# A fused attention and expert kernel: the exponential taken before the transpose, and the batch's scaling work dealt out anew

## Chip, cores and metric

The kernel runs on one core of a Trainium2 chip. The metric is the device time of one execution in microseconds (us). Before the change, three timed runs took 1038.11, 1041.52 and 1040.85 us (median 1040.85). A fourth execution was recorded by the profiler.

## The reference, cut to what matters

Sixteen batches of 256 rows of width 2048 pass a grouped attention (32 heads of 64 share 8 groups of keys and values, and keys and values are the same array `ctx`) and then a mixture of 8 low-rank experts of rank 16.

```python
def attention(q, k, v, mask):          # q = layernorm(x), k = v = ctx
    scores = einsum('bsgrd,btgd->bgrst', q, k) / 8 + mask      # 256 x 256 per head
    probs = softmax(scores, axis=-1)
    return einsum('bgrst,btgd->bsgrd', probs, v)
x = x + attention(layernorm(x), ctx, ctx, mask)
y = layernorm(x)
scores = 8 * softmax(y @ Wr.T + br)
low = einsum('bsd,hrd->bshr', y, A)
x = x + 2 * einsum('bshr,hor,bsh->bso', low, B, scores)
```

## The kernel before, in words

A tile is 128 rows, so a batch has two tiles and there are 32 in all. The kernel is written engine by engine, with every wait given by hand. All engines walk the same grid: tiles `t`, and in each tile 16 slots `k`. A slot handles one pair of heads. For each engine a table (`PE_SLOTS`, `DVE_SLOTS`, `ACT_SLOTS`, `POOL_SLOTS`, `SP_SLOTS`) gives what it does in each slot, in order. An engine runs its list strictly in that order. An entry such as `(2, "KMAX", 0)` is side work for the tile two ahead, part 0; the names in `OF_BATCH` run only where that tile begins a batch.

One pair of heads `n` passes these stations:

- SCORES (TensorE, L361 to L366): two heads' scores for 256 keys each, in two f16 passes with the high and low half of the keys, into one of two PSUM banks. It waits until the masks of the pair two before are done.
- MASK0, MASK1 (VectorE, L486): one head each. A custom operation adds the scaled mask, multiplies by -1 and takes the row minimum (the negative maximum).
- SHIFT (ScalarE, one slot later, L678): Identity on each row block, with the maximum as bias.
- TURN (TensorE, three slots after SCORES, L368): four 128x128 transposes in f32 into a bank.
- EXP (ScalarE, L672): Exp out of that bank into `probs`, in column form, with the batch's scale `exp_scale` from a pointer.
- REST (GpSimd, L743): the part of `probs` that its upper 16 bits do not hold, in f16.
- VALUES (TensorE, six slots after SCORES, L377): twelve products with the high and low halves of the values. A column of ones gives the softmax sums.
- REC, NORM (VectorE): reciprocal of the sums and division, per group.

The side work of a tile: BN1, AG1, LN1, XN1, QH, QL (first layernorm, split of the queries, transposed by DMA as QT), RES (residual), BN2, AG2, LN2 (statistics of the second), XT (16 transposes of x1), LOW (32 products with A and the router, in two parts), R0 to R5 (the router's softmax on VectorE, L532, with REXP on ScalarE between R2 and R3), LT (the transpose of `routed`, then its move by ScalarE), FIN (four products with B, added by VectorE), OUT.

The side work of a batch, done in the even tile two tiles ahead: KMAX (largest absolute value of `ctx_in`), KALL (its spread over partitions by TensorE), KOP 0 to 7 (a power of two and the factors made from it), KOP 8 (the scaled mask, L601), KV 0 (the high half of the values, f16, L610), KV 1 (`ctx_in` scaled in place, L614), VL (GpSimd: the low half, two subtractions, L780), DUP 0 and DUP 1 (VectorE: the high and low halves copied twice side by side, two copies each, L625), KT 0 to 3 (DMA transposes of these into `kT`).

Of the kernel before, what the change touches and what calls it, by code (L numbers as in the profile page):

```python
# [75 lines left out]
]  # L76
ACT_SLOTS = [
    ["EXP", "SHIFT", (-2, "LT", 0)],
    ["EXP", (-1, "XT", 0), "SHIFT"],
    ["EXP", "SHIFT"],  # L80
    ["EXP", "SHIFT", (-1, "XT", 1)],
    ["EXP", "SHIFT"],
    ["EXP", "SHIFT", (1, "XN1", 1)],
    ["EXP", "SHIFT"],
    ["EXP", "SHIFT"],
    ["EXP", (-1, "XT", 2), "SHIFT"],
    [(-1, "XT", 3), "EXP", (1, "QH", 1), "SHIFT"],
    ["EXP", "SHIFT"],
    ["EXP", "SHIFT"],
    ["EXP", "SHIFT"],  # L90
    ["EXP", "SHIFT"],
    [(2, "XN1", 0), "EXP", "SHIFT"],
    ["EXP", (-1, "REXP", 0), "SHIFT", (2, "QH", 0)],
]
POOL_SLOTS = [
    ["REST"],
    ["REST"],
    [(1, "QL", 0), (1, "VL", 0), "REST"],
    ["REST", (1, "QL", 1)],
    ["REST"],  # L100
    [(1, "VL", 1), "REST"],
    ["REST"],
    [(-1, "RES", 2), (-1, "RES", 3), "REST"],
    ["REST", (2, "LN1", 0)],
    ["REST"],
    ["REST", (1, "QL", 2)],
    ["REST", (1, "QL", 3), (0, "RES", 0)],
    ["REST", (-1, "LN2", 0)],
    ["REST"],
    ["REST"],  # L110
    ["REST", (0, "RES", 1)],
]
SP_SLOTS = [
    [(1, "KT", 2)],
    [],
    [],
    [(1, "KT", 3)],
    [(1, "QT", 1)],
    [(-3, "OUT", 0)],
    [],  # L120
    [],
    [(3, "X", 0), (3, "CTX", 0)],
    [(1, "QT", 2)],
    [(1, "QT", 3)],
    [],
    [(2, "QT", 0), (2, "KT", 0)],
    [],
    [(2, "KT", 1)],
    [],
]  # L130
# [704 lines left out]
```

## Time and profile before

| | us |
|---|---|
| timed runs, median (lowest to highest) | 1040.85 (1038.11 to 1041.52) |
| profiled execution, its own time | 1037.61 |
| its span, first to last instruction | 1035.8 |
| TensorE busy (matmul) | 962.7 |
| VectorE busy | 923.4 |
| ScalarE busy | 933.6 |
| GpSimd busy | 934.5 |

TensorE's granted clock is at its full level (1.00) in every stretch read. PE is TensorE, PEld its weight loads, DVE VectorE, ACT ScalarE, POOL GpSimd, SP SyncE, which issues the DMAs. An instruction's duration includes its way through the pipe, so the next one on the engine can start some 0.1 us before it ends; where a price matters, the distance from start to start is used. Matmul ends are modelled, so TensorE's starts are safer than its busy time.

### The profile page before, as it was taken

The page shows a single profiled execution, that of the slowest core. Times are in us where ns is not written, and L with a number is a line of the kernel's source. Part 1 is how long each engine was busy: PE and PEld are TensorE (multiplying, and loading weights), DVE is VectorE, ACT ScalarE, POOL GpSimd, SP SyncE. Part 2 cuts the span into 40 slices and gives each one's busy share as a digit, 9 for nine tenths or more (in the row PEclk, how much of TensorE's full clock was granted, in tenths as well). Part 3 has the DMA queues.
Part 4 walks back from the last instruction along what each step waited for, and adds up shares of the span by engine and source line. Part 5 has one row for each costly group of instructions (what it writes and reads, how often), then busy time and mean ns, then how long its engine had stood idle before and what let it go on. Part 6 is the DMA issues. An engine that isn't in the chain of part 4 may idle for free.

```text
span 1035.8 us, 33871 instructions
## 1 busy us (share of the span) xinstructions
PE 962.7 (93%) x12112; PEld 839.9 (81%) x12112; DVE 923.4 (89%) x3460; ACT 933.6 (90%) x1889; POOL 934.5 (90%) x967
## 2 busy tenths in 40 slices
PE   0889999999999999999999999999999999999996
PEld 0778888888888888888887888888888888888884
DVE  4789989999898999989899898999989899998774
ACT  2799999999999999999998999999999999999982
POOL 3599998999999898999999999899999989899872
PEclk9999999999999999999999999999999999999999
DMA  9536373563927537374662927446383653825312
GB/s 281 128 55 126 70 183 114 101 187 53 215 73 159 139 70 217 53 180 99 152 152 41 211 73 177 121 100 188 52 215 73 159 139 53 230 50 111 114 43 82
DMA packets 219638, 130.45 MB, mean 126 GB/s; under 512 B 206289, under 2 KB 206545, under 8 KB 211153
## 3 DMA queue, kind: packets, MB, share of 16 engines
q1 hardware_dynamic: 219472, 128.29, 51.7%
q8 instruction: 99, 1.62, 0.6%
q14 instruction: 67, 0.54, 0.2%
HBM read 44.37 MB, written 33.55 MB: 75 GB/s over the span
## 4 chain that ended last, share of the span: by engine, by line
PE 76%; DVE 11%; POOL 4%; ACT 4%; issue 3%; DMA 1%; SPq 0%; DVEq 0%; ACTq 0%
PE t_bank L373 18%; PE m_bank L436 11%; PE m_bank L425 9%; PE s_bank L364 9%; PE s_bank L365 9%; PE o_bank L391 5%; PE m_bank L418 5%; PE o_bank L393 5%; PE o_bank L392 5%; ACT scores L682 2%; POOL probs_low L746 2%; DVE v_high L610 2%; DVE scores L494 2%; DVE mask_scaled L601 1%; DVE routed L555 1%
## 5 line engine op out<-in xcount | busy, mean ns | idle before, releaser
L746 POOL TENSOR_TENSOR probs_low<-probs 128x512 f16<-128x512 f32 x512 | 535.4, 1062 | 26.2 <-ACT probs L675 25.3
L682 ACT ACTIVATE scores<-scores,neg_max 128x256 f32<-128x256 f32 x1024 | 464.3, 508 | 0.0
L494 DVE CUSTOM_DVE_ANT_0 scores<-s_bank,mask_scaled 128x256 f32<-128x256 f32 x1024 | 399.3, 413 | 61.1 <-PE s_bank L365 55.9
L675 ACT ACTIVATE probs<-t_bank,exp_scale 128x512 f32<-128x512 f32 x512 | 351.7, 687 | 45.4 <-PE t_bank L373 44.3
L373 PE MATMUL t_bank<-ident,scores 128*128 128x128 f32 x2048 | 311.2, 275 | 4.5 <-ACT scores L682 2.1
L373 PEld LDWEIGHTS t_bank<-ident,scores 128*128 128x128 f32 x2048 | 239.4, 141 | 72.2 <-issue 47.2
L364 PE MATMUL s_bank<-kT,qT 128*128 128x256 f16 x1024 | 252.0, 273 | 21.2 <-DMA kT<-k_twice 18.6
L365 PE MATMUL s_bank<-kT,qT 128*128 128x256 f16 x1024 | 251.9, 273 | 0.0
L391 PE MATMUL o_bank<-v_high,probs 128*128 128x65 f16 x2048 | 237.6, 194 | 6.0 <-DVE x L510 3.3
L392 PE MATMUL o_bank<-v_low,probs 128*128 128x64 f16 x2048 | 238.3, 193 | 0.0
L393 PE MATMUL o_bank<-v_high,probs_low 128*128 128x65 f16 x2048 | 237.9, 193 | 0.0
L391 PEld LDWEIGHTS o_bank<-v_high,probs 128*128 128x128 bf16 x2048 | 192.1, 98 | 10.9 <-issue 6.9
L392 PEld LDWEIGHTS o_bank<-v_low,probs 128*128 128x128 bf16 x2048 | 188.6, 98 | 6.2 <-issue 0.7
L758 POOL TENSOR_TENSOR x<-x,x_in 128x512 f32<-128x512 f32 x128 | 169.3, 1325 | 24.5 <-DVE x L510 24.5
L393 PEld LDWEIGHTS o_bank<-v_high,probs_low 128*128 128x128 f16 x2048 | 189.3, 97 | 0.0
L752 POOL TENSOR_TENSOR q_split<-xn,q_split 128x512 f16<-128x512 f32 x128 | 151.1, 1181 | 9.4 <-ACT q_split L690 9.4
L425 PE MATMUL m_bank<-w_sb,x1T 128*128 128x136 f32 x1024 | 131.6, 282 | 0.8 <-ACT x1T L702 0.8
L436 PE MATMUL m_bank<-b_sb,routedT 128*128 128x512 f32 x256 | 125.9, 595 | 0.4 <-ACT routedT L712 0.4
L425 PEld LDWEIGHTS m_bank<-w_sb,x1T 128*128 128x128 f32 x1024 | 123.0, 190 | 1.3 <-ACT x1T L702 1.0
L364 PEld LDWEIGHTS s_bank<-kT,qT 128*128 128x128 f16 x1024 | 100.4, 98 | 28.2 <-issue 20.6
L510 DVE SCALAR_TENSOR_TENSOR x<-o_bank,v_unscale,recip 128x256 f32<-128x256 f32 x256 | 119.8, 468 | 0.1
L365 PEld LDWEIGHTS s_bank<-kT,qT 128*128 128x128 f16 x1024 | 100.3, 98 | 7.5
(56 smaller groups left out, 1173.0 us busy)
## 6 DMA issues: line engine op xcount, KB each, us to landing
x_in<-in_x SPq DMA_DIRECT2D x32, 1024.0 KB, 6.1
out<-x SPq DMA_DIRECT2D x32, 1024.0 KB, 4.9
ctx_in<-in_ctx SPq DMA_DIRECT2D x16, 512.0 KB, 8.9
qT<-q_split SPq DMA_TRANSPOSE x128, 3.2
b_sb<-in_wb SPq DMA_DIRECT2D x1, 1024.0 KB, 8.5
kT<-k_twice SPq DMA_TRANSPOSE x64, 3.3
mask_in<-in_mask SPq DMA_DIRECT2D x1, 256.0 KB, 6.1
w_sb<-in_wr SPq DMA_DIRECT2D x1, 64.0 KB, 12.7
```

The lines of the kernel that those rows point to most:

```text
L364: pe.matmul(to, q, kT[b % 2][0][:, g, :], start=True, stop=False)
L365: last = pe.matmul(to, q, kT[b % 2][1][:, g, :], start=False, stop=True)
L373: last = pe.transpose(t_bank[n % 2][:, (2 * c + r) * P:(2 * c + r + 1) * P], scores_sb[n % 4][:, r, c * P:(c + 1) * P], ident32[:])
L391: pe.matmul(to, high, v1, start=c == 0, stop=False)
L392: pe.matmul(to[:, 0:HD], high, v_low[b % 2][:, c, g, :], start=False, stop=False)
L393: last = pe.matmul(to, low, v1, start=False, stop=c == TPB - 1)
L425: last = pe.matmul(b[:, 0:ROUTED], x1T[:, c, :], w_sb[:, c, :], start=c == 0, stop=c == DCH - 1)
L436: pe.matmul(b[:], routedT[:], b_sb[:, part * CH:(part + 1) * CH], start=True, stop=True).then_inc(fin_ready, 1)
L494: dve.tensor_tensor_reduce(scores_sb[n % 4][:, r, :], s_bank[n % 2][:, r * SEQ:(r + 1) * SEQ], mask_scaled[t // TPB % 2][:, t % TPB, :], - ...
L675: act.activation(probs[n % RING][:].rearrange("p c r s -> p (c r s)"), t_bank[n % 2][:], ACT.Exp, scale=exp_scale[:, t // TPB % 2:t // TPB ...
L682: last = act.activation(s, s, ACT.Identity, bias=neg_max[:, n % 4, r:r + 1], scale=-1.0)
L746: pool.tensor_tensor(probs_low[n % RING][:].rearrange("p c r s -> p (c r s)"), p, p.bitcast(BF16)[:, 1::2], ALU.subtract).then_inc(rest_re ...
```

## The change

The exponential moves from the column form, after the transpose, to the row form, before it: where SHIFT was, ScalarE now takes Exp with the maximum as bias and a scale of -1, and where EXP was it copies the turned block out of PSUM (MOVE). The batch's scale can then no longer be applied by the exponential. It is applied by VectorE's mask operation, whose multiplier becomes the pointer `neg_scale` in place of the constant -1.0. The scaled mask and the high half of the values are made by ScalarE (KM, KVH). The low half is made by one VectorE operation, (ctx x scale) - high, in place of the scaling in place and GpSimd's two subtractions. All five slot tables are written anew. The core of the diff (unchanged slots of the tables left out):

```diff
-LAG_SHIFT, LAG_T, LAG_EXP, LAG_REST, LAG_PV = 1, 3, 3, 4, 6
+LAG_EXP, LAG_T, LAG_MOVE, LAG_REST, LAG_PV = 1, 3, 3, 4, 6
 PE_SLOTS = [
...
-    ["SCORES", "TURN", "VALUES"],
-    ["SCORES", "TURN", "VALUES", (2, "KALL", 0)],
-    ["SCORES", (-2, "FIN", 2), (-2, "FIN", 3), "TURN", "VALUES", (-1, "XT", 2)],
-    ["SCORES", (-1, "XT", 3), "TURN", "VALUES"],
-    ["SCORES", "TURN", "VALUES", (-1, "LOW", 0)],
-    ["SCORES", "TURN", "VALUES"],
+    ["SCORES", "TURN", (2, "KALL", 0), "VALUES"],
+    ["SCORES", (-2, "FIN", 2), "TURN", "VALUES"],
+    ["SCORES", (-2, "FIN", 3), "TURN", "VALUES"],
+    ["SCORES", "TURN", (-1, "XT", 2), "VALUES", (-1, "XT", 3)],
     ["SCORES", "TURN", "VALUES"],
+    ["SCORES", (-1, "LOW", 0), "TURN", "VALUES"],
...
 DVE_SLOTS = [
-    [(-1, "NORM", 4), (-2, "R", 4), "MASK0", "MASK1", (-2, "R", 5), (-1, "REC", 5)],
+    [(-2, "R", 4), "MASK0", (-2, "R", 5), (-1, "NORM", 4), "MASK1"],
...
-    ["MASK0", "MASK1", (-2, "FIN", 0), (-1, "NORM", 6)],
-    ["MASK0", "MASK1"],
-    [(2, "KMAX", 0), (1, "DUP", 0), (-2, "FIN", 1), "MASK0", "MASK1", (-1, "REC", 7)],
-    [(2, "BN1", 2), (2, "KOP", 0), "MASK0", "MASK1", (-1, "NORM", 7)],
+    ["MASK0", "MASK1", (-1, "BN2", 1), (-2, "FIN", 0), (-1, "NORM", 6)],
+    ["MASK0", "MASK1", (2, "KMAX", 0), (-2, "FIN", 1), (-1, "REC", 7)],
+    [(2, "BN1", 2), "MASK0", "MASK1"],
+    ["MASK0", (2, "KOP", 0), "MASK1", (-1, "NORM", 7)],
...
-    [(2, "KOP", 5), (2, "KOP", 6), (1, "DUP", 1), "MASK0", (2, "KOP", 7), "MASK1"],
-    [(-1, "BN2", 2), (2, "KOP", 8), (2, "KV", 0), "MASK0", (0, "NORM", 1), "MASK1"],
-    [(0, "REC", 2), "MASK0", "MASK1"],
-    ["MASK0", (-1, "BN2", 3), "MASK1", (-1, "AG2", 0), (0, "NORM", 2), (0, "REC", 3)],
-    ["MASK0", (0, "BN2", 0), (-1, "R", 0), "MASK1", (-1, "R", 1)],
-    [(0, "NORM", 3), "MASK0", (-1, "R", 2), "MASK1", (2, "KV", 1), (0, "REC", 4), (-1, "R", 3)],
+    ["MASK0", (2, "AG1", 0), "MASK1", (2, "KOP", 6), (0, "NORM", 1), (1, "DUP", 1)],
+    ["MASK0", (-1, "BN2", 2), "MASK1", (2, "KOP", 7)],
+    [(-1, "BN2", 3), (0, "REC", 2), "MASK0", "MASK1", (-1, "AG2", 0), (0, "NORM", 2)],
+    ["MASK0", "MASK1", (0, "BN2", 0)],
+    [(2, "KV", 0), "MASK0", (0, "REC", 3), (-1, "R", 0), "MASK1", (-1, "R", 1), (0, "NORM", 3), (-1, "R", 2)],
+    ["MASK0", "MASK1", (-1, "R", 3), (2, "DUP", 0), (0, "REC", 4)],
 ACT_SLOTS = [
-    ["EXP", "SHIFT", (-2, "LT", 0)],
-    ["EXP", (-1, "XT", 0), "SHIFT"],
+    ["MOVE", "EXP"],
+    ["MOVE", (-2, "LT", 0), "EXP", (-1, "XT", 0)],
...
+    ["MOVE", "EXP", (2, "KVH", 0)],
+    ["MOVE", "EXP", (2, "KM", 0)],
...
 SP_SLOTS = [
...
-    [(1, "KT", 3)],
     [(1, "QT", 1)],
+    [(3, "CTX", 0)],
+    [],
+    [(3, "X", 0)],
+    [],
+    [],
+    [(1, "QT", 2), (2, "KT", 0), (2, "KT", 1), (1, "QT", 3)],
     [(-3, "OUT", 0)],
...
-    [(3, "X", 0), (3, "CTX", 0)],
...
             def turn(n):
-                wait_for(pe, shifted, n + 1)
+                wait_for(pe, exp_done, n + 1)
...
                 dve.tensor_tensor_reduce(
                     scores_sb[n % 4][:, r, :], s_bank[n % 2][:, r * SEQ:(r + 1) * SEQ],
-                    mask_scaled[t // TPB % 2][:, t % TPB, :], -1.0, BIG, ALU.add, ALU.min,
+                    mask_scaled[t // TPB % 2][:, t % TPB, :], neg_scale[:, t // TPB % 2:t // TPB % 2 + 1], BIG, ALU.add, ALU.min,
                     neg_max[:, n % 4, r:r + 1]).then_inc(masked, 1)
...
+            def values_low(b):
+                dve.wait_ge(v_high_ready, b + 1)
+                dve.wait_ge(k_step, K_STEPS * b + 6)
+                dve.scalar_tensor_tensor(v_low[b % 2][:], ctx_in[:].rearrange("p c (g d) -> p c g d", g=NG), ctx_pow[:, 2:3],
+                                         v_high[b % 2][:, :, :, 0:HD], ALU.mult, ALU.subtract).then_inc(k_step, 1)
...
-            def exponentiate(t, n):
+            def exponentiate(n):
+                for r in range(2):
+                    wait_for(act, masked, 2 * n + r + 1)
+                    p = scores_sb[n % 4][:, r, :]
+                    last = act.activation(p, p, ACT.Exp, bias=neg_max[:, n % 4, r:r + 1], scale=-1.0)
+                last.then_inc(exp_done, 1)
+
+            def probs_move(n):
                 wait_for(act, turned, n + 1)
                 wait_for(act, pv_done, n - RING + 1)
-                act.activation(probs[n % RING][:].rearrange("p c r s -> p (c r s)"), t_bank[n % 2][:], ACT.Exp,
-                               scale=exp_scale[:, t // TPB % 2:t // TPB % 2 + 1]).then_inc(probs_ready, 1)
...
+                act.copy(probs[n % RING][:].rearrange("p c r s -> p (c r s)"), t_bank[n % 2][:]).then_inc(probs_ready, 1)
...
+            def values_high(b):
+                act.wait_ge(k_step, K_STEPS * b + 6)
+                wait_for(act, pv_done, (b - 1) * TPB * SLOTS)
+                act.activation(v_high[b % 2][:, :, :, 0:HD], ctx_in[:].rearrange("p c (g d) -> p c g d", g=NG), ACT.Copy,
+                               scale=ctx_pow[:, 2:3]).then_inc(v_high_ready, 1)
+
+            def mask_scale(b):
+                act.wait_ge(k_step, K_STEPS * b + 9)
+                wait_for(act, masked, (b - 1) * TPB * NH)
+                wait_for(act, mask_loaded, 16 if b == 0 else 0)
+                act.activation(mask_scaled[b % 2][:], mask_in[:], ACT.Copy, scale=ctx_pow[:, 3:4]).then_inc(mask_ready, 1)
...
-            def values_low(b, c):
-                pool.wait_ge(k_step, K_STEPS * b + 12)
-                pool.tensor_tensor(v_low[b % 2][:, c, :, :], ctx_in[:, c, :].rearrange("p (g d) -> p g d", g=NG),
-                                   v_high[b % 2][:, c, :, 0:HD], ALU.subtract).then_inc(v_ready, 1)
```

## Rows read from the trace of the kernel before

**Rows 1.** Busy us (and instructions) of each engine in one two-tile period: PE, PEld, DVE, ACT, POOL.
```profile
414.21:475.70 61.49, 59.51 (x757) 52.15 (x757) 57.48 (x217) 58.25 (x120) 58.38 (x61) 1.00 0.52 131
```

**Rows 2.** Timeline of TensorE: start us, duration us, instruction [idle before <- releaser].
```profile
27.44 0.37 PE L364 MATMUL s_bank<-kT,qT 128*128 128x256 f16 x1 [18.55 <-DMA kT<-k_twice]
...
419.79 2.02 PE L425 MATMUL m_bank<-w_sb,x1T 128*128 128x136 f32 x16
421.64 0.60 PE L373 MATMUL t_bank<-ident,scores 128*128 128x128 f32 x4
...
422.44 0.27 PE L364 MATMUL s_bank<-kT,qT 128*128 128x256 f16 x1
...
424.91 0.27 PE L364 MATMUL s_bank<-kT,qT 128*128 128x256 f16 x1
...
428.03 0.30 PE L431 MATMUL m_bank<-ident,routed 128*128 128x128 f32 x1 [1.55 <-DVE routed L555]
```

**Rows 3.** Timeline of VectorE around the end of the even tile.
```profile
414.13 1.18 DVE L601 TENSOR_SCALAR mask_scaled<-mask_in,ctx_pow 128x512 f32<-128x512 f32 x1
...
416.80 0.41 DVE L494 CUSTOM_DVE_ANT_0 scores<-s_bank,mask_scaled 128x256 f32<-128x256 f32 x1
...
417.14 0.47 DVE L510 SCALAR_TENSOR_TENSOR x<-o_bank,v_unscale,recip 128x256 f32<-128x256 f32 x1
417.54 0.41 DVE L494 CUSTOM_DVE_ANT_0 scores<-s_bank,mask_scaled 128x256 f32<-128x256 f32 x1
...
421.84 0.36 DVE L539 SCALAR_TENSOR_TENSOR low_sb<-w_neg_sums,ln_mv,m_bank 128x136 f32<-128x136 f32 x1 [0.20 <-PE m_bank L425]
...
424.15 1.45 DVE L614 TENSOR_SCALAR ctx_in<-ctx_in,ctx_pow 128x1024 f32<-128x1024 f32 x1
...
426.93 0.95 DVE L555 SCALAR_TENSOR_TENSOR routed<-low_sb,gate_scale,gates 128x128 f32<-128x128 f32 x1
...
434.95 1.71 DVE L625 COPY k_twice<-v_high 128x1024 f16<-128x1024 f16 x2
```

**Rows 4.** Waits in that period: engine, line, waited for: us in total, times, longest.
```profile
DVE scores L494 <- PE s_bank L365: 2.1, 3, 1.5
...
PEld t_bank L373 <- ACT scores L682: 1.1, 4, 0.4
...
PE o_bank L391 <- DVE x L510: 0.2, 1, 0.2
```

**Rows 5.** Groups of the whole span: count, busy us, mean ns of one, idle before.
```profile
L746 POOL TENSOR_TENSOR probs_low<-probs 128x512 f16<-128x512 f32 x512 | 535.4, 1062 | 26.2 <-ACT probs L675 25.3
L682 ACT ACTIVATE scores<-scores,neg_max 128x256 f32<-128x256 f32 x1024 | 464.3, 508 | 0.0
...
L675 ACT ACTIVATE probs<-t_bank,exp_scale 128x512 f32<-128x512 f32 x512 | 351.7, 687 | 45.4 <-PE t_bank L373 44.3
...
L565 DVE SCALAR_TENSOR_TENSOR x<-m_bank,x 128x512 f32<-128x512 f32 x128 | 85.6, 669 | 7.0 <-PE m_bank L436 5.5
...
L702 ACT COPY x1T<-m_bank 128x512 f32<-128x512 f32 x128 | 74.8, 585 | 9.9 <-PE m_bank L418 7.6
...
L780 POOL TENSOR_TENSOR v_low<-ctx_in,v_high 128x512 f16<-128x512 f32 x32 | 38.3, 1196 | 0.0
```

**Rows 6.** Logits step of the last two tiles: duration ns min/median/max.
```profile
L547 DVE SCALAR_TENSOR_TENSOR logits<-low_sb,ln_scale,br_sb x2: 227/506/786, 1006.6 to 1024.3; 128x8 f32<-128x8 f32 x2
```

**Rows 7.** Two VectorE operations of one element: constant factor, pointer factor (ns min/median/max).
```profile
L589 DVE TENSOR_SCALAR ctx_pow<-ctx_pow x15: 147/148/151, 45.3 to 905.3; 128x1 f32<-128x1 f32 x15
...
L552 DVE TENSOR_SCALAR gate_scale<-gate_rec,ln_scale x30: 202/205/206, 87.1 to 979.8; 128x1 f32<-128x1 f32 x30
```

**Rows 8.** Timeline of SyncE's DMA issues in the head.
```profile
16.50 1.37 SPq L308 DMA_TRANSPOSE qT<-q_split  x1
17.92 7.37 SPq L316 DMA_TRANSPOSE kT<-k_twice  x4
```

**Rows 9.** Loads of `x_in` (line 295) from 414 to 538 us.
```profile
DMA to landing us min/median/max: 4.8/6.3/8.9
```

More of the change, by code:

```diff
@@ L87 @@
[L87 to L93, printed above, removed]
+    ["MOVE", "EXP"],
+    ["MOVE", (-2, "LT", 0), "EXP", (-1, "XT", 0)],
+    ["MOVE", (1, "QH", 0), "EXP", (-1, "XT", 1)],
+    ["MOVE", "EXP"],
+    ["MOVE", "EXP", (1, "XN1", 1)],
+    ["MOVE", "EXP"],
+    ["MOVE", "EXP"],
+    ["MOVE", "EXP"],
+    [(1, "QH", 1), "MOVE", "EXP", (-1, "XT", 2)],
@@ L94 @@
+    [(-1, "XT", 3), "MOVE", "EXP"],
+    ["MOVE", "EXP", (2, "KVH", 0)],
+    ["MOVE", "EXP", (2, "KM", 0)],
+    ["MOVE", "EXP"],
+    ["MOVE", (2, "XN1", 0), "EXP"],
+    ["MOVE", "EXP"],
+    [(-1, "REXP", 0), "MOVE", "EXP"],
 ]
 POOL_SLOTS = [
+    [(-1, "RES", 1), "REST"],
     ["REST"],
     ["REST"],
[L98 to L108, printed above, removed]
+    ["REST", (1, "QL", 0)],
+    [(-1, "RES", 2), "REST", (1, "QL", 1)],
     ["REST"],
     ["REST"],
-    ["REST", (0, "RES", 1)],
+    ["REST", (-1, "RES", 3)],
+    ["REST"],
+    [(1, "QL", 2), "REST"],
+    ["REST", (2, "LN1", 0)],
+    ["REST", (0, "RES", 0)],
+    [(1, "QL", 3), "REST"],
+    [(-1, "LN2", 0), "REST"],
+    ["REST"],
+    ["REST"],
 ]
 SP_SLOTS = [
-    [(1, "KT", 2)],
+    [(1, "KT", 3)],
@@ L115 @@
     [],
     [],
-    [(1, "KT", 3)],
     [(1, "QT", 1)],
+    [(3, "CTX", 0)],
[4 more added lines that the diff above has]
+    [(1, "QT", 2), (2, "KT", 0), (2, "KT", 1), (1, "QT", 3)],
     [(-3, "OUT", 0)],
     [],
+    [(2, "QT", 0)],
     [],
-    [(3, "X", 0), (3, "CTX", 0)],
[L123 to L128, printed above, removed]
+    [(2, "KT", 2)],
     [],
 ]
-OF_BATCH = ("KT", "KMAX", "KOP", "KV", "DUP", "KALL", "VL", "CTX")
+OF_BATCH = ("KT", "KMAX", "KOP", "KV", "DUP", "KALL", "KVH", "KM", "CTX")
@@ L249, in build @@
         masked = sem("masked")
[L250 removed]
+        exp_done = sem("exp_done")
         turned = sem("turned")
@@ L649, in side @@
                 elif task == "KV":
-                    values_scaled(t // TPB, part)
+                    values_low(t // TPB)
                 else:
@@ L671, in _ @@
         def _(act):
-            def exponentiate(t, n):
+            def exponentiate(n):
[5 more added lines that the diff above has]
+            def probs_move(n):
                 wait_for(act, turned, n + 1)
                 wait_for(act, pv_done, n - RING + 1)
-                act.activation(probs[n % RING][:].rearrange("p c r s -> p (c r s)"), t_bank[n % 2][:], ACT.Exp,
-                               scale=exp_scale[:, t // TPB % 2:t // TPB % 2 + 1]).then_inc(probs_ready, 1)
-            def shift(n):
-                for r in range(2):
-                    wait_for(act, masked, 2 * n + r + 1)
-                    s = scores_sb[n % 4][:, r, :]
-                    last = act.activation(s, s, ACT.Identity, bias=neg_max[:, n % 4, r:r + 1], scale=-1.0)
-                last.then_inc(shifted, 1)
+                act.copy(probs[n % RING][:].rearrange("p c r s -> p (c r s)"), t_bank[n % 2][:]).then_inc(probs_ready, 1)
             def q_high(t, half):
@@ L727, in slot @@
                 te, _, ne = pair(t, k, LAG_EXP)
-                ts, _, ns = pair(t, k, LAG_SHIFT)
+                tm, _, nm = pair(t, k, LAG_MOVE)
                 for entry in ACT_SLOTS[k]:
@@ L731, in slot @@
                         if present(te):
-                            exponentiate(te, ne)
-                    elif entry == "SHIFT":
-                        if present(ts):
-                            shift(ns)
+                            exponentiate(ne)
+                    elif entry == "MOVE":
+                        if present(tm):
+                            probs_move(nm)
                     elif side_tile(t, entry) is not None:
@@ L789, in side @@
                     ln_root(t, 0)
-                elif task == "LN2":
+                else:
                     ln_root(t, 1)
-                else:
-                    values_low(t // TPB, part)
             def slot(t, k):
```

65 lines of the change are left out of this document (23 added, 42 removed), and 1 row of the table DVE_SLOTS.

## Prediction

> **What bounds the kernel now.** I began with busy time by stretch. Two tiles (one batch) repeat every 61.49 us; in one such period TensorE is busy for 59.51 us, GpSimd for 58.38, ScalarE for 58.25, VectorE for 57.48 [rows 1]. Four engines are nearly full and TensorE is the fullest: its 1.98 us of idle time, and starts that are stretched without counting as idle, are all that the steady part can win.
>
> Then TensorE's own order of time. One wait holds most of the idle time: the turn of `routed` (LT) starts at 428.03 after 1.55 us of nothing, released by VectorE's line 555 [rows 2]. The second part of LOW ends where the next TURN starts, at 421.64, so LT comes 6.39 us after it, and TensorE had work for some 4.7 of these. VectorE's order [rows 3] shows why: R0 of the router starts at 421.84, R5 at 426.93, and between them stand two NORMs, five masks and the scaling of `ctx_in` (line 614, 1.45 us). That scaling comes in even tiles alone, and only their chain is so late. Last the waits of the period by pair of engines: ScalarE holds TensorE's turns for 1.1 us, VectorE holds VALUES for 0.2; VectorE itself waits 2.1 us for scores [rows 4]. GpSimd, 95% busy, holds TensorE nowhere in this period.
>
> So the pace is TensorE's work plus a few waits for VectorE and ScalarE.
>
> **The change part by part.**
>
> *ScalarE.* The shift on rows (Identity, bias from a pointer, 508 ns) becomes Exp in that form. No row shows Exp on rows of 256. Exp on 512 elements from PSUM with a pointer operand takes 687 ns, a plain copy of that form 585 [rows 5]; the 102 ns may be the function's or the pointer's. Bounds for the row Exp: 0 or 102 ns dearer. I take 0, since the pointer is there before and after. The move out of PSUM takes the copy's price: 32 x 0.10 = 3.2 us less per batch. Added are the high values, 1024 elements, at most two of these copies, 1.17; and the mask, 512 elements, at most the 0.69 of the Exp of that size. Net at least -1.3 us per batch. (At the dear end 64 x 0.10 = 6.4 us come on top, and ScalarE would pass TensorE.) The saving stands where the wait arises, in the pass from a turn to the next row operation. ScalarE's LT, which waits for TensorE's, moves from slot 0 to slot 1, with one row operation less behind it: of 1.1 us I take -0.9 (0 to -1.1).
>
> *GpSimd.* Two subtractions of 1.20 us per batch go [rows 5]. In the steady part nobody waits for it: 0. In the first tiles, where it is behind, -2 us once (0 to -2.4).
>
> *VectorE.* Out go scaled mask and high values (2.67 us from 414.13 to the next mask at 416.80) and the scaling in place (1.45) [rows 3]: about 4.0 us per batch, with their overlaps. In comes one SCALAR_TENSOR_TENSOR of 1024 elements. On 512 it takes 0.67 us [rows 5]; twice that, with the 0.15 of an almost empty operation [rows 7] counted once, is 1.2. It reads two tensors from SBUF. Such operations vary: the logits step, 8 elements wide, takes 227 ns at best and 786 at worst [rows 6], its input being no larger. So the price is 1.2 us at least, at most 1.2 plus one whole subtraction on GpSimd, 1.06 [rows 5], that is 2.3; I take 1.65.
>
> The page "SBUF — State Buffer" of the Trainium skill, section "Who interferes with whom", names the cause: a VectorE operation with two SBUF inputs and a GpSimd operation that reads SBUF shut each other out for a whole instruction. The spread of the logits step agrees; by the rule the full 2.3 is the value to use.
>
> The mask operation changes too: its scale was the constant -1.0 and is now a pointer. Two TENSOR_SCALARs of one element show what that can cost: constant 148 ns, pointer 205 [rows 7]. I take +0.06 us on each of 64 masks, 3.8 us per batch (bounds 0, if the load of the scalar hides behind the instruction before, and 3.8). VectorE then needs 57.5 - 4.0 + 1.65 + 3.8 = 59.0 us per batch: more than before.
>
> *LT of the even tile.* Between R0 and R5 the scaling (1.45) goes, and the copies of the high keys (DUP 0, two in 1.71 us [rows 3]) come; a NORM (0.40 to the next start) and a mask (0.34) move behind R5, four masks get 0.06 dearer: 1.71 - 1.45 - 0.74 + 0.24 = -0.24. Three things take that back: router steps R1 and R5 read two SBUF tensors too and now follow closer on each other (0 to 0.4), and the new operation stands ahead of R0. Adding up its slots 12 and 13, VectorE reaches it 0.7 us after TensorE begins slot 14; with a mask and a reciprocal behind it R0 can start after 2.4 to 3.5 us, where LOW ends after 2.3 (0.44 of scores, 1.85 of LOW from 419.79 to 421.64 [rows 2]) and R0 began 0.2 later. Delay 0 to 1.0. In all -0.24 to +1.2; I take +0.5.
>
> *LT of the odd tile.* Neither DUP 0 nor the new operation there, and a NORM and a mask go behind R5: -0.2.
>
> *KALL moves up,* from the end of slot 7 to the middle of slot 6, and its maximum from slot 6 to the end of slot 5. At 1.24 us a slot (two in 422.44 to 424.91 [rows 2]) and with the side work of each, TensorE reaches KALL 11.0 us into the even tile. VectorE with masks at 0.40 us has the maximum at 11.6 (11.0 with the old masks). TensorE would wait with VALUES and the next scores behind it: +0.5 (0 to 0.7).
>
> *VALUES:* the 2.67 us block in slot 11 is gone: -0.2.
>
> *SyncE.* `ctx_in` goes ahead of `x_in`, the store behind both. `x_in` was issued behind the store, which has twice the bytes of `ctx_in`, and landed 4.8 to 8.9 us after issue [rows 9]. The keys' transposes ahead of it wait for DUP 1, which now stands behind the masks of slot 10, so it is issued some 1.5 us later; but its reader is a slot later and less is ahead of it: 0. The store now waits behind the transposes too, and its buffer is needed half a tile later: 0.
>
> *The head.* TensorE's first scores wait until 27.44 for `kT` [rows 2]. SyncE issues transposes from 16.50 on, and four of the keys from 17.92 take 7.37 us, some 2 more than four times the 1.37 of one [rows 8]; they wait for GpSimd's low half. Without that: -2 us (0 to -2).
>
> *Sum.* Per batch -0.9 + 0.5 - 0.2 + 0.5 - 0.2 = -0.3, over some 14 batches that load a next one -4 us; with -2 and -2, -8 us. The profiled execution took 1037.6 us (span 1035.8), 3 less than the median of the timed runs, 1040.9. From the one 1029.6 follows, from the other 1033. I say **1031**.
>
> **The rivals.**
>
> *The pointer costs nothing.* VectorE needs 55.2 us, KALL waits 0.1 and LT 0.25 less: -0.95 x 14 - 4 = -17: 1021; and 1010 if the new operation never meets GpSimd (another 0.8 x 14). For it: a pipeline could hide the load. Against: 148 and 205 ns.
>
> *No change.* By the rule of the two SBUF inputs, the new operation takes 2.3 us, all of the 0.65 added lands in LT's wait: 14 x 0.65 = 9 more: 1040. For it: GpSimd has little idle time; against: it gets 2.4 us freer.
>
> *VectorE becomes the bound: slower.* It idles 61.49 - 57.48 = 4.0 us per batch, 2.1 of it for scores [rows 1, 4]. At 59.0 us of work a period of 61.2 leaves 2.2. If the 4.0 are forced by LOW and the router chain, the period is 63.0: 1.5 x 14 - 4 = +17: 1056. It decides from 2.5 us of forced idle time on. For it: most of VectorE's K work still falls into the even tile; against: its wait for scores shrinks by itself as it falls behind.
>
> **How the numbers follow.** The forecast has 0.40 (its own range 1022 to 1037), the free pointer 0.22, no change 0.18, VectorE as the bound 0.20. Less than 0.3% (3 us) can't be told from none. Faster: 0.40 + 0.22 + 0.01 of the third = 0.63; same 0.17; slower 0.20. The range, 1009 to 1050, takes in the free pointer with its lower end and the nearer half of the last rival.
>
> **What would show it.** Masks at 0.47 us on average if the pointer costs, at 0.41 if not; row Exp at 0.51, the move at 0.59; the new operation between 1.2 and 2.3; LT's wait still there, once per batch and over 1.5 us, and a new one at KALL; first scores near 25.4 us; VectorE at 59 us per period. I am wrong if LT's wait is gone, if the masks cost what they did, or if Exp on rows is dearer than Identity and ScalarE comes onto the path.

## The result, and the profile after

The changed kernel takes **1025.68 us** (median of 6 runs, 1023.46 to 1026.92); the kernel before, measured beside it, 1039.01. The ratio is 0.9868, with a 95% interval of 0.9848 to 0.9888: 1.3% faster. The forecast was 1031, so direction and place are right, but the gain is 13 us where I summed 8, and several terms are not the ones I named.

The profiled execution after took 1023.46 us (span 1021.6), before 1037.61 (span 1035.8): 14.2 us less. Where they lie is seen from one repeating event, the second part of LOW of an odd tile, which returns every two tiles. First the stretches of the kernel after (start:end, length, then busy us of PE, PEld, DVE, ACT, POOL): one period, and the 13 periods from one such event to another.

```profile
409.19:470.02 60.83, 58.98 (x758) 51.85 (x757) 58.35 (x215) 56.77 (x121) 56.13 (x59) 1.00 0.57 132
141.71:932.48 790.77, 766.71 (x9817) 673.95 (x9817) 760.30 (x2783) 738.11 (x1561) 729.75 (x755) 1.00 0.55 132
```

The same 13 periods of the kernel before:

```profile
143.39:944.68 801.29, 774.40 (x9817) 678.12 (x9817) 748.68 (x2809) 757.27 (x1535) 759.00 (x781) 1.00 0.55 130
```

Up to the first event the gain is 143.39 - 141.71 = 1.7 us; over 13 periods 801.29 - 790.77 = 10.5, or 0.81 a period (61.64 to 60.83); behind them 1035.8 - 944.68 = 91.1 became 89.1, another 2.0. ScalarE lost 1.5 us of work a period and GpSimd 2.3, VectorE gained 0.9: it is at 58.35 of 60.83 us in the period shown. TensorE's instructions are the same, yet it is busy 0.6 us less per period: distances from start to start that do not count as idle have become shorter.

The mean of the 13 hides one thing. Two of the periods before take 62.47 and 62.46 us, the other eleven 61.47 to 61.53; after, all 13 take 60.81 to 60.86. So a usual period gained 0.65 us, and 2 of the 10.5 us are the two long ones. In both of them the copies of DUP 0, 1.71 us in a usual period, take 0.9 us longer: a subtraction of GpSimd begins with them, where in a usual period it begins 0.13 us later and the first copy passes. One of the long periods (stretch), its copies and that subtraction, which is VL, one of the two that the change removes:

```profile
512.14:574.61 62.47, 59.87 (x758) 52.24 (x757) 58.35 (x218) 58.28 (x119) 58.39 (x61) 1.00 0.56 121
...
558.01 2.60 DVE L625 COPY k_twice<-v_high 128x1024 f16<-128x1024 f16 x2
...
558.02 1.12 POOL L780 TENSOR_TENSOR v_low<-ctx_in,v_high 128x512 f16<-128x512 f32 x1
```

The last section shows how such an encounter works.

TensorE's timeline after, to be held against [rows 2]:

```profile
27.76 0.37 PE L365 MATMUL s_bank<-kT,qT 128*128 128x256 f16 x1 [18.70 <-DMA kT<-k_twice]
...
416.44 0.60 PE L374 MATMUL t_bank<-ident,scores 128*128 128x128 f32 x4
...
423.06 0.30 PE L432 MATMUL m_bank<-ident,routed 128*128 128x128 f32 x1 [1.62 <-DVE routed L556]
...
461.36 0.29 PE L413 MATMUL m_bank<-ident,ctx_max 128*128 128x128 f32 x1 [0.23 <-DVE ctx_max L571]
```

The first scores start no earlier (27.76, before 27.44). LT of the even tile still waits, 1.62 us for 1.55 before. KALL waits now, but 0.23 us.

VectorE's timeline after, around the head's first values and the even tile's router chain, against [rows 3]:

```profile
11.37 1.28 DVE L604 SCALAR_TENSOR_TENSOR v_low<-ctx_in,ctx_pow,v_high 128x1024 f16<-128x1024 f32 x1 [0.19 <-ACT v_high L692]
12.58 0.75 DVE L616 COPY k_twice<-v_high 128x1024 f16<-128x1024 f16 x2
...
415.05 1.43 DVE L604 SCALAR_TENSOR_TENSOR v_low<-ctx_in,ctx_pow,v_high 128x1024 f16<-128x1024 f32 x1
...
416.90 0.32 DVE L540 SCALAR_TENSOR_TENSOR low_sb<-w_neg_sums,ln_mv,m_bank 128x136 f32<-128x136 f32 x1
...
419.67 2.20 DVE L616 COPY k_twice<-v_high 128x1024 f16<-128x1024 f16 x2
...
422.38 0.53 DVE L556 SCALAR_TENSOR_TENSOR routed<-low_sb,gate_scale,gates 128x128 f32<-128x128 f32 x1
...
450.65 1.29 DVE L556 SCALAR_TENSOR_TENSOR routed<-low_sb,gate_scale,gates 128x128 f32<-128x128 f32 x1
```

From R0 to R5 it is 422.38 - 416.90 = 5.48 us, before 5.09: the scaling is gone from between them, and the copies of DUP 0 (2.20 us there) have taken its place. R0 starts 0.46 us behind the TURN that follows LOW (416.44), before 0.20.

The waits of the period after (engine, line, waited for: us in total, times, longest), against [rows 4]:

```profile
PE m_bank L432 <- DVE routed L556: 1.6, 1, 1.6
...
PEld t_bank L374 <- ACT scores L667: 0.7, 3, 0.3
DVE scores L495 <- PE s_bank L366: 0.7, 2, 0.4
...
PE m_bank L413 <- DVE ctx_max L571: 0.2, 1, 0.2
```

ScalarE holds the turns for 0.7 us (1.1 before), VALUES no longer waits for VectorE, and VectorE waits 0.7 us for scores where it waited 2.1.

The groups of the whole span after (count, busy us, mean ns of one, idle before), against [rows 5, 6]:

```profile
L667 ACT ACTIVATE scores<-scores,neg_max 128x256 f32<-128x256 f32 x1024 | 471.1, 517 | 5.9 <-DVE neg_max L495 5.9
L495 DVE CUSTOM_DVE_ANT_0 scores<-s_bank,mask_scaled,neg_scale 128x256 f32<-128x256 f32 x1024 | 452.0, 468 | 31.1 <-PE s_bank L366 30.7
...
L673 ACT COPY probs<-t_bank 128x512 f32<-128x512 f32 x512 | 300.4, 587 | 38.1 <-PE t_bank L374 37.4
...
L556 DVE SCALAR_TENSOR_TENSOR routed<-low_sb,gate_scale,gates 128x128 f32<-128x128 f32 x32 | 28.8, 901 | 0.1
...
L604 DVE SCALAR_TENSOR_TENSOR v_low<-ctx_in,ctx_pow,v_high 128x1024 f16<-128x1024 f32 x16 | 22.8, 1423 | 0.2 <-ACT v_high L692 0.2
...
L616 DVE COPY k_twice<-v_low 128x1024 f16<-128x1024 f16 x32 | 18.2, 609 | 0.0
...
L548 DVE SCALAR_TENSOR_TENSOR logits<-low_sb,ln_scale,br_sb 128x8 f32<-128x8 f32 x32 | 13.6, 425 | 0.0
```

Exp on rows costs 517 ns (Identity 508), the move 587, a mask 468 (413 before, as e1 below has it again), the new operation 1.42 us.

### The profile page after: what moved, and what is told of

Read it like the earlier page. It is cut to its first block, busy times and chain, and to the rows that moved or that the text cites. A ratio compares the mean times of both kernels' runs of the same rounds, so it can differ in the third digit from the quotient of the medians.

```text
span 1021.6 us, 33855 instructions
## 1 busy us (share of the span) xinstructions
PE 952.1 (93%) x12112; PEld 834.2 (82%) x12112; DVE 940.3 (92%) x3428; ACT 910.6 (89%) x1921; POOL 899.1 (88%) x935
## 3 DMA queue, kind: packets, MB, share of 16 engines
q8 instruction: 99, 1.62, 0.7%
## 4 chain that ended last, share of the span: by engine, by line
PE 67%; DVE 22%; issue 6%; POOL 2%; ACT 2%; DMA 1%; SPq 0%; DVEq 0%; ACTq 0%
PE t_bank L374 16%; PE m_bank L426 9%; PE m_bank L437 8%; PE s_bank L365 8%; PE s_bank L366 8%; DVE scores L495 7%; PE m_bank L419 4%; PE o_bank L392 4%; PE o_bank L394 4%; PE o_bank L393 4%; DVE k_twice L616 2%; DVE ln_stats L523 2%; DVE v_low L604 2%; DVE x L511 2%; DVE ctx_max L571 2%
## 5 line engine op out<-in xcount | busy, mean ns | idle before, releaser
L495 DVE CUSTOM_DVE_ANT_0 scores<-s_bank,mask_scaled,neg_scale 128x256 f32<-128x256 f32 x1024 | 452.0, 468 | 31.1 <-PE s_bank L366 30.7
L667 ACT ACTIVATE scores<-scores,neg_max 128x256 f32<-128x256 f32 x1024 | 471.1, 517 | 5.9 <-DVE neg_max L495 5.9
L673 ACT COPY probs<-t_bank 128x512 f32<-128x512 f32 x512 | 300.4, 587 | 38.1 <-PE t_bank L374 37.4
L365 PE MATMUL s_bank<-kT,qT 128*128 128x256 f16 x1024 | 252.3, 273 | 20.5 <-DMA kT<-k_twice 18.7
L764 POOL TENSOR_TENSOR x<-x,x_in 128x512 f32<-128x512 f32 x128 | 166.4, 1300 | 21.2 <-DVE x L511 21.2
L758 POOL TENSOR_TENSOR q_split<-xn,q_split 128x512 f16<-128x512 f32 x128 | 149.0, 1165 | 12.3 <-ACT q_split L680 12.3
L437 PE MATMUL m_bank<-b_sb,routedT 128*128 128x512 f32 x256 | 130.9, 595 | 0.4 <-ACT routedT L714 0.4
L426 PE MATMUL m_bank<-w_sb,x1T 128*128 128x136 f32 x1024 | 129.1, 279 | 0.8 <-ACT x1T L704 0.8
```

The lines of the kernel that those rows point to most:

```text
L365: pe.matmul(to, q, kT[b % 2][0][:, g, :], start=True, stop=False)
L426: last = pe.matmul(b[:, 0:ROUTED], x1T[:, c, :], w_sb[:, c, :], start=c == 0, stop=c == DCH - 1)
L437: pe.matmul(b[:], routedT[:], b_sb[:, part * CH:(part + 1) * CH], start=True, stop=True).then_inc(fin_ready, 1)
L495: dve.tensor_tensor_reduce(scores_sb[n % 4][:, r, :], s_bank[n % 2][:, r * SEQ:(r + 1) * SEQ], mask_scaled[t // TPB % 2][:, t % TPB, :], n ...
L667: last = act.activation(p, p, ACT.Exp, bias=neg_max[:, n % 4, r:r + 1], scale=-1.0)
L673: act.copy(probs[n % RING][:].rearrange("p c r s -> p (c r s)"), t_bank[n % 2][:]).then_inc(probs_ready, 1)
```

## The experiments

Twelve kernels ran. Each ratio is against the kernel before as measured beside it (1039.0 beside the change, 1037.3 to 1038.0 beside the others). Differences between rows are therefore good to about 2 us, and the period is the safer measure: the mean over the same 13 periods as above, from each kernel's own trace, and behind it the middle one of the 13. For the kernel before they are 61.64 and 61.48.

| run | edit | us | ratio (95%) | period us: mean, middle |
|---|---|---|---|---|
| after | | 1025.7 | 0.9868 (0.9848 to 0.9888) | 60.83, 60.83 |
| e1_mask_const | constant mask multiplier | 1017.7 | 0.9819 (0.9804 to 0.9833) | 60.38, 60.36 |
| e7_before_pointer | before, multiplier by pointer | 1056.4 | 1.0181 (1.0166 to 1.0197) | 62.92, 62.92 |
| e4_old_tables | new operations, old order | 1033.0 | 0.9960 (0.9945 to 0.9975) | 61.30, 61.10 |
| e3_move_slow | move at the old price | 1030.0 | 0.9937 (0.9920 to 0.9954) | 61.08, 61.08 |
| e2_dup_late | DUP 0 out of the router chain | 1020.9 | 0.9842 (0.9827 to 0.9857) | 60.21, 60.20 |
| e5_pool_load | GpSimd's load put back | 1042.0 | 1.0042 (1.0027 to 1.0056) | 61.89, 61.78 |
| e9_pool_load_mid | the same, from the second batch | 1034.7 | 0.9964 (0.9952 to 0.9977) | 61.34, 61.31 |
| e10_before_small_low | before, GpSimd's low half cut | 1034.2 | 0.9968 (0.9958 to 0.9977) | 61.52, 61.50 |
| e6_late_weights | `b_sb` loaded behind the first keys | 1021.8 | 0.9847 (0.9833 to 0.9862) | 60.84, 60.82 |
| e8_q_scale | no pointer, nothing left out | 1016.8 | 0.9810 (0.9790 to 0.9830) | 60.36, 60.35 |
| e11_q_scale_dup | e8 with DUP 0 late | 999.9 | 0.9636 (0.9621 to 0.9650) | 58.83, 58.83 |
| e12_all_three | e11 with `b_sb` late | 998.4 | 0.9625 (0.9609 to 0.9641) | 58.82, 58.82 |

**What does the pointer cost?** In e1 the mask operation takes a constant; each batch's own factor is left out of it.

```diff
-  mask_scaled[...], neg_scale[:, t // TPB % 2:t // TPB % 2 + 1], BIG, ALU.add, ALU.min,
+  mask_scaled[...], -2.0 ** -21, BIG, ALU.add, ALU.min,
```

> The changed kernel with a constant multiplier in the mask operation again (-2^-21 in place of the batch's own factor, so a batch whose power of two is another gets other scores). Theory: the pointer costs 0.06 us on each mask, 3.8 us of VectorE per batch, and about 0.5 us of it is on the path through the maximum for KALL and through LT: masks back at 413 ns, TensorE's wait for KALL near 0, LT's wait 0.2 us shorter, 1025.7 - 14 x 0.6 = about 1017. Rival, VectorE sets the pace as a whole: all 3.8 us per batch show, 14 x 3.8 = 53 us less, bounded by TensorE's work to about 985. Rival, VectorE is hidden: 1025.

The period of e1, and its LT of the even tile, from the stretches and TensorE's timeline:

```profile
410.96:471.30 60.34, 58.66 (x757) 51.78 (x756) 55.77 (x215) 56.73 (x121) 56.04 (x59) 1.00 0.58 133
```

```profile
419.44 0.30 PE L432 MATMUL m_bank<-ident,routed 128*128 128x128 f32 x1 [1.63 <-DVE routed L556]
```

The mask is back at 413 ns, VectorE has 2.6 us less to do per period, and the kernel gains 8 us (5 by the ratios, 0.47 in the middle period). But LT's wait stands unchanged at 1.63 us: it does not follow from how full VectorE is as a whole. In e7 the kernel before gets the pointer alone, with the same value of -1.0.

```diff
-  mask_scaled[...], -1.0, BIG, ALU.add, ALU.min,
+  mask_scaled[...], minus_ones[:, 0:1], BIG, ALU.add, ALU.min,
```

> The kernel before with one edit: the mask's multiplier -1.0 read through a pointer. Theory: masks go from 413 to about 470 ns, VectorE needs 3.5 us more per batch, of which the even tile's LT and the block of slot 11 show some 0.4 to 0.8: 1037 + 14 x 0.6 = 1043 to 1050. Rival, VectorE is off the path here: 1037. Rival, VectorE is near the bound here already: over 1055.

It costs 18.7 us there, over twice as much. In 12 of its periods (stretch of the trace) VectorE is busy for 726 of 755 us and is the fullest engine, TensorE for 721:

```profile
143.94:898.94 755.00, 721.33 (x9063) 627.98 (x9062) 726.19 (x2594) 701.34 (x1417) 701.76 (x721) 1.00 0.53 127
```

That is the rival "VectorE becomes the bound", in the kernel before: VectorE's work per period grows by 3.0 us (57.5 to 60.5), 1.6 of them fit into the 4.0 us that it idled, 2.4 (28.8 / 12) stay idle, and the period grows by the other 1.4.

**Order or operations?** e4 runs the new operations in the old order of slots (the tables of all five queues put back, KVH and KM in slots 10 and 11 of ScalarE; GpSimd without VL). A few of its lines:

```diff
-    [(2, "KV", 0), "MASK0", (0, "REC", 3), (-1, "R", 0), "MASK1", (-1, "R", 1), (0, "NORM", 3), (-1, "R", 2)],
-    ["MASK0", "MASK1", (-1, "R", 3), (2, "DUP", 0), (0, "REC", 4)],
+    ["MASK0", (0, "BN2", 0), (-1, "R", 0), "MASK1", (-1, "R", 1)],
+    [(0, "NORM", 3), "MASK0", (-1, "R", 2), "MASK1", (2, "KV", 0), (0, "REC", 4), (-1, "R", 3)],
...
+    ["MOVE", "EXP", (-2, "LT", 0)],
```

> The changed kernel's operations in the old slot tables: exponential and move stand where shift and exponential stood, the scaled mask and the high values on ScalarE in slots 11 and 10, the new low-half operation where the scaling in place stood (last slot of the even tile), GpSimd's subtractions gone. Theory: the operations give the gain and the new order gives a part of it back at KALL: LT waits about 1.7 us as before, KALL does not wait, 1020 to 1028. Rival, the new order is what gained: 1035 to 1040.

1033.0: my theory, by which the new order gives gain back, falls. How the gain divides depends on the measure. By the ratios the operations alone are worth 0.4% (4 us) and the order the remaining 0.9% (9 us). By the middle period the operations bring 0.38 us (61.48 to 61.10) and the order 0.27 (to 60.83). Part of the difference lies in stretches of e4 in which TensorE's granted clock is lower (its third last column below), as it is in no period of the traces before and after. One period, 8 us out of it, and the end:

```profile
753.34:816.09 62.75, 60.94 (x757) 53.50 (x756) 56.97 (x216) 57.10 (x122) 56.23 (x59) 0.97 0.52 127
790.00:798.00 8.00, 6.42 (x66) 5.60 (x63) 6.72 (x26) 6.13 (x15) 7.39 (x8) 0.79 0.18 35
967.90:1030.54 62.64, 52.72 (x581) 42.68 (x579) 41.39 (x143) 33.05 (x79) 34.70 (x37) 0.95 0.18 70
```

In the 8 us TensorE had first idled for 1.58 us at LT; a mean of 0.79 means that part of them ran at 1.2 GHz instead of 2.4. Besides, the new operation takes 1.76 us on average in e4, 1.42 after the change: the order also sets what it costs. In e4 VectorE waits for scores for 3.5 us per period, after the change for 0.7.

**What is the cheaper move worth?** In e3 ScalarE's move out of PSUM is Identity with a pointer scale of 1.0.

```diff
-  act.copy(probs[...], t_bank[n % 2][:])
+  act.activation(probs[...], t_bank[n % 2][:], ACT.Identity, scale=one[:])
```

> The changed kernel with the move out of PSUM at the price of the old Exp of that form: Identity with a scale of 1.0 from a pointer, in place of a copy. Theory: the cheaper move is worth the ScalarE waits that went, 0.3 to 0.9 us per batch: 687 ns each, 1030 to 1038. Rival, ScalarE is off the path and its relief gave nothing: 1026. It also tells whether the 102 ns between the old Exp and a copy are the pointer's: if Identity with a pointer takes 687 ns they are, at 585 they are the function's.

The group of this line, in the span of e3:

```profile
L676 ACT ACTIVATE probs<-t_bank,one 128x512 f32<-128x512 f32 x512 | 354.3, 692 | 21.1 <-PE t_bank L375 20.8
```

692 ns: the 102 ns between Exp and copy in [rows 5] were the pointer's, not the function's. (The mask's scaling on ScalarE agrees: 722 ns with a pointer, 615 the one time that e8 below does it with a constant.) Of the 0.105 x 32 = 3.4 us per batch 0.25 us reach the period; in all it is 4.4 us, 7 by the ratios.

**Does DUP 0 hold LT?** e2 moves the copies of the high keys from slot 15 to slot 5 of the next tile, and the transposes of the keys behind them.

```diff
-    ["MASK0", "MASK1", (2, "KMAX", 0), (-2, "FIN", 1), (-1, "REC", 7)],
+    ["MASK0", "MASK1", (2, "KMAX", 0), (1, "DUP", 0), (-2, "FIN", 1), (-1, "REC", 7)],
...
-    ["MASK0", "MASK1", (-1, "R", 3), (2, "DUP", 0), (0, "REC", 4)],
+    ["MASK0", "MASK1", (-1, "R", 3), (0, "REC", 4)],
```

> The changed kernel with the copies of the high keys (DUP 0) moved from the last slot of the even tile, ahead of R4 and R5, to slot 5 of the odd tile, and the four key transposes moved behind them in the DMA queue. Theory: DUP 0 is what makes LT wait 1.6 us in the even tile: the wait goes, 14 x 1.6 = 22 us less, about 1003. Rival, VectorE is the bound as a whole and the same work is only late elsewhere: 1020 to 1026, with new waits of TensorE for masks. Rival, the keys come too late: a wait for kT at the start of a batch, slower than 1026.

The waits of a period of e2:

```profile
PE s_bank L365 <- DVE neg_max L495: 0.6, 1, 0.6
...
PE m_bank L432 <- DVE routed L556: 0.3, 1, 0.3
```

LT's 1.6 us are gone, 0.3 stay; TensorE now waits for a mask as well, and the period falls by 0.62. Besides, the head gets later by 3.8 us (first scores at 31.58), since the first keys are copied later too. VectorE, at 58.6 of 60.2 us, passes the wait on.

**Does GpSimd's relief count?** e5 and e9 give GpSimd two subtractions per batch back, on data that nobody uses, behind QL 0 as before. That is now slots 3 and 6 where the kernel before had 2 and 5, so the load is put back but not its old place. In e5 they read `b_sb`.

```diff
-    ["REST", (1, "QL", 0)],
+    ["REST", (1, "QL", 0), (1, "VL", 0)],
...
+            def extra(c):
+                pool.wait_ge(weights_loaded, 64)
+                pool.tensor_tensor(spare[:, c, :], b_sb[...], b_sb[...], ALU.subtract)
```

> The changed kernel with GpSimd's two subtractions per batch put back as spare work of the same shape in the slots where the old kernel had them (slots 3 and 6 of the odd tile); their result is used by nobody. Theory: GpSimd's relief is worth up to 2 us in the first tiles and nothing after: 1025.7 to 1028. Rival, the relief carries the gain (GpSimd feeds VALUES and shares its SBUF port with VectorE's two-input operations): 1030 to 1037.

The 16.4 us that e5 loses say little: in the head GpSimd waited 3.9 us for that load. e9 reads the mask instead and begins with the second batch.

```diff
+            def extra(b, c):
+                if b:
+                    pool.wait_ge(mask_loaded, 16)
+                    pool.tensor_tensor(spare[:, c, :], m, m, ALU.subtract)
```

> As e5, but the spare subtractions read the mask, which is loaded early, and are left out for the first batch, so that the head is that of the changed kernel. Theory after e5: GpSimd's late QL holds ScalarE's XN1 and with it the exponentials, 0.9 us per batch in the steady part: 1025.7 + 13 x 0.9 = about 1037. Rival, what e5 lost was its head, which waited for a late load: 1026 to 1029.

9.0 us slower than the change. In the profiled executions it is 11.6 us: 3.2 ahead of the first event, 6.6 over the 13 periods (0.51 each) and 1.8 behind them, where TensorE's granted clock is lower as well (0.95 in the last 61.6 us, 0.99 in the last 60.1 of the change). Ahead of the first event TensorE waits for GpSimd itself, 3.1 us (1.1 after the change, 2.7 before it): the second batch's subtractions fall into the second tile. The three lines are of before, after and e9:

```profile
PE o_bank L391 <- POOL probs_low L746: 2.7, 5, 0.8
...
PE o_bank L392 <- POOL probs_low L752: 1.1, 1, 1.1
...
PE o_bank L394 <- POOL probs_low L754: 3.1, 4, 1.1
```

In the steady part no wait of TensorE for GpSimd has grown. What has grown in a period of e9 (451.45 to 512.76) is two waits for VectorE, LT by 0.3 us, now in the odd tile too, and KALL by 0.2, together the 0.5 of the period:

```profile
PE m_bank L434 <- DVE routed L558: 1.9, 2, 1.6
...
PE m_bank L415 <- DVE ctx_max L573: 0.4, 1, 0.4
```

VectorE's groups have grown as well, in the span of e9 (against L616, L556 and L548 after):

```profile
L558 DVE SCALAR_TENSOR_TENSOR routed<-low_sb,gate_scale,gates 128x128 f32<-128x128 f32 x32 | 30.7, 959 | 0.1
...
L618 DVE COPY k_twice<-v_low 128x1024 f16<-128x1024 f16 x32 | 25.8, 846 | 0.0
...
L550 DVE SCALAR_TENSOR_TENSOR logits<-low_sb,ln_scale,br_sb 128x8 f32<-128x8 f32 x32 | 19.6, 612 | 0.0
```

Low keys 609 to 846 ns, logits 425 to 612, `routed` 901 to 959: 7.6 + 6.0 + 1.9 = 15.5 us more on VectorE, about one per batch, for work that is the same. So GpSimd's load reaches TensorE through VectorE: the two waits say so here, and the two long periods of the kernel before say it again. ScalarE's wait for GpSimd before `xn` grew too, from 4.5 to 11.2 us, and its share was not separated.

e10 takes the load from the kernel before: its low half is cut to one element per instruction and otherwise left at zero.

```diff
-  pool.tensor_tensor(v_low[b % 2][:, c, :, :], ctx_in[...], v_high[b % 2][:, c, :, 0:HD], ALU.subtract)
+  pool.tensor_tensor(v_low[b % 2][:, c, 0:1, 0:1], ctx_in[...][:, 0:1, 0:1], v_high[b % 2][:, c, 0:1, 0:1], ALU.subtract)
```

> The kernel before with GpSimd's two subtractions per batch cut down to one element each (the low half of the values and keys is zero but for that). Theory after e5: GpSimd's relief is worth 0.5 to 0.9 us per batch here too, 1037.7 - 14 x 0.7 = 1025 to 1031, and 1 or 2 us in the head. Rival, it counts only under the new tables: 1036 to 1038.

3.9 us; in the profiled execution 1.7 us up to the first event and 0.12 per period. The 0.12 is the two long periods of the kernel before, which are gone (the longest is 61.68 now); the middle period is unchanged (61.48 and 61.50). In the old order the relief is worth nothing in a usual period: the copies of the high keys get shorter (920 to 601 ns), those of the low keys (413 to 678) and `routed` (731 to 1023) longer.

**What holds the head?** e6 loads the 1 MB of `b_sb` behind the transposes of the first tile, with a semaphore of its own for its first reader.

```diff
-            sp.dma_start(b_sb[:], wb).then_inc(weights_loaded, 16)
...
+                if (t, k) == (0, 0):
+                    sp.dma_start(b_sb[:], wb).then_inc(b_loaded, 16)
```

> The changed kernel with the 1 MB load of b_sb issued after the first transposes instead of before them, and a semaphore of its own. Theory: in the head the first two key transposes take 4.76 us in place of 2.7 because they queue behind this load, and that, not GpSimd's low half, is what holds the first scores at 27.8 us: first scores at 22 to 24 us, 3 to 5 us less, 1021 to 1023. Rival, the keys' chain through VectorE and ScalarE holds them: first scores stay at 27 to 28, 1025.

SyncE's issues in the head of the kernel after:

```profile
12.88 3.30 SPq L328 DMA_DIRECT2D b_sb<-in_wb  x1
...
16.69 4.76 SPq L317 DMA_TRANSPOSE kT<-k_twice  x2
```

and of e6, with its first scores:

```profile
16.21 2.74 SPq L318 DMA_TRANSPOSE kT<-k_twice  x2
```

```profile
25.38 0.37 PE L367 MATMUL s_bank<-kT,qT 128*128 128x256 f16 x1 [16.32 <-DMA kT<-k_twice]
```

Without the load ahead of them the first two transposes take 2.74 us instead of 4.76, and the scores start 2.4 us earlier: that load held the keys, not GpSimd. The kernel gains 3.9 us by the medians and 2 by the ratios. I had expected the scores earlier still.

**A kernel that beats both.** e8 removes the pointer without leaving anything out: the factor goes into the scale of the queries' layernorm, the mask is scaled once for all batches, and the mask operation gets a constant.

```diff
-  mask_scaled[b % 2][:, t % TPB, :], neg_scale[...], BIG, ALU.add, ALU.min,
+  mask_scaled[:, t % TPB, :], -2.0 ** -23, BIG, ALU.add, ALU.min,
...
-  pool.tensor_scalar(ln_var[which][:], var, EPS, (Q_SCALE ** -2, 1.0)[which], ALU.add,
+  pool.tensor_scalar(ln_var[which][:], var, EPS, (q_inv[:, b % 2:b % 2 + 1], 1.0)[which], ALU.add,
```

> The changed kernel with the batch's power of two put into the layernorm's scale of the queries (one constant of GpSimd's LN1 becomes a pointer), so that the mask operation has a constant again and the mask is scaled once for all batches. Nothing is left out. Theory: as the constant mask of e1, with 0.6 us of ScalarE per batch less: 1015 to 1018. Rival, the added wait of LN1 for the factor makes the queries late: 1025 or more.

1016.8 (one of its four runs took 1021.2). e11 adds the late DUP 0 of e2, with the keys' transposes in slots 3 and 9 where e2 has 6 and 9, and ahead of those of the queries; e12 adds the late `b_sb` of e6.

> The kernel of e8 (the factor in the queries' scale, masks with a constant) with the copies of the high keys moved out of LT's chain as in e2, and their four transposes behind the next batch's first query transpose, so that the head is less late than in e2. Theory: with 3.8 us less on VectorE the wait for LT is not paid elsewhere: 1016.8 - 14 x 1.4 + 1 to 2 in the head = 998 to 1003. Rival, the 1.6 us wait is only exchanged for masks as in e2: 1010 to 1013.

> The kernel of e11 with the late load of b_sb of e6. Theory: its 4 us in the head add to e11: 994 to 999. Rival, the head's gain is eaten by the keys' transposes, which are later here: as e11.

A period of e11:

```profile
401.41:460.30 58.89, 58.61 (x758) 51.84 (x757) 54.44 (x215) 56.32 (x121) 56.43 (x59) 1.00 0.54 137
```

TensorE is busy for 58.61 of 58.89 us. Each step alone shortened the period by 0.63 us (e2) or 0.48 (e8), both together by 2.00 (26 us in all): one takes away the chain, the other the load, and each had been hidden behind the other. What the other place of the transposes adds to this was not run alone. e12 gets only 1.5 us from the late `b_sb`; its first keys are copied late, and its first scores start at 29.10, 1.1 us ahead of e11's. It is the best version: 998.4 us, 3.75% under the kernel before.

## Why the prediction was right or wrong

**Right.** Faster, within the range. Most of the signs named ahead are in the profile: the pointer costs 55 ns a mask (0.06 forecast), so the rival of the free pointer is out (e1 gives its price: 1017.7 where I had 1021); Exp on rows costs 9 ns more than Identity did; the move takes the copy's price; VectorE went to 58.4 us per period (59.0); LT's wait stayed, since DUP 0 came into the scaling's place (e2); KALL waits, VALUES no longer does.

**Sizes of the terms, in the period shown.** ScalarE -0.9: its wait in the turns fell by 0.4, and e3 shows that a saving of 3.4 us of work brings 0.25. LT of the even tile +0.5: the wait grew by 0.07. R0 came 0.26 us later behind LOW, which is the low part of the delay that I allowed for the new operation, and the chain to R5 became 0.39 longer, but `routed` itself took 0.53 us instead of 0.95. LT of the odd tile -0.2: 0, no row shows a wait there before or after. KALL +0.5: +0.23. VALUES -0.2: the 0.2 are gone. The new operation 1.65: 1.42. The waits add up to -0.3, as forecast, but that is luck, since each is of another size. The period shown fell by 0.66 (61.49 to 60.83): the rest is not in waits that a row names. TensorE's idle time fell by 0.13 in it, its busy time by 0.53.

**The step that failed: "in the steady part nobody waits for it: 0" for GpSimd.** I looked for direct waits of TensorE. Put back in the new order, that load costs 0.5 us per period (e9), through LT and KALL, which wait for VectorE. In the old order it made two of 13 periods 1 us longer, and its relief brings nothing in the others (e10): it is worth what the order makes of it. The spread of the logits step in [rows 6], which I used to price one operation, is how GpSimd's load enters VectorE at many of them. The term for the first tiles, -2, held as far as rows show it: ahead of the first event TensorE's waits for GpSimd fell from 2.7 us to 1.1.

**The order.** I had priced its moves one by one (LT, KALL, VALUES) to about +0.6 a batch. e4 shows the whole rewrite of the tables as a gain, 0.27 us in the middle period and 7 to 9 us in all. What I did not price is that VectorE waited 2.1 us per period for scores while TensorE waited for VectorE elsewhere; after, it waits 0.7. That TensorE's many short delays fall for this reason is argued, not shown, and which of the moves brings most was not tried.

**The head: -2, measured +0.3.** The reason was wrong. The low half came earlier, but the first two of the keys' transposes still took 4.76 us, and 2.74 only when the load of `b_sb` ahead of them was moved (e6).

**Not in the sum at all:** the tail, 2.0 us less behind the last period of the 13, whose cause was not looked for, and the two long periods before, another 2.0.

**The rivals.** "No change" by the rule of two SBUF inputs asked 2.3 us of the new operation; its longest of 16 is 1.55. The mechanism is there, but the operation met only the last 0.35 to 0.47 us of one of GpSimd's, never a whole one (last section). "VectorE becomes the bound" asked 1056 from 2.5 us of forced idle time on. In the new order it isn't so, but e7 reaches 1056.4 with the old one, if by other parts (60.5 us of work and 2.4 idle per period where I had 59.0 and 4.0).

## What to carry to other kernels

A pointer in place of a constant on an operation that runs 1024 times is a cost of its own; look for a place where the factor can ride on a smaller operation, as on a layernorm scale here. When several engines are nearly full, a single repair is mostly passed on to the next wait: pair the one that shortens the chain with the one that takes load off the same engine. An engine for which nobody waits can still be what makes another engine's operations long: compare the shortest and longest durations of the same instruction, and look at what the other engine was doing at its start, before its relief is priced at nothing.
